# Attention with two buffers of probabilities, the next step's softmax placed inside the block loop, and all normalisation on ScalarE

## The edit

There are two SBUF tiles of probabilities, `probs_even` (896 wide) and `probs_odd` (1024 wide), one for the steps of each parity. Room for the second comes from `wo_hi` and `wo_lo`, which keep 6 slots in place of 8, and from one staging buffer of two slots in place of two; loads of weights and of Wo rows now take turns in it, the conversions of the projection weights stand one step earlier, and those of the Wo rows are at steps 4 and 5 (heads 0 and 1 of the next group) and at step 0 (heads 2 and 3 of the own group) in place of steps 4 to 7. The next step's scores, maxima, inverses, exponentials and normalisations are issued at places inside this step's loop over blocks; the places come from tables by the number of blocks n = i + 1 and by head (place t < n is after block t, places n and later lie behind the loop). VectorE no longer normalises; ScalarE normalises all four heads in every step. The projections run one step further ahead, so that gaps C of step 0 and A and B of step 1 are done ahead of the loop. The four heads of the output product are issued in one piece.

```diff
-SPLIT_UNITS = {2: (0, 1), 3: (2, 3), 4: (4, 5)}
-SPLIT_WO = {4: 0, 5: 1, 6: 2, 7: 3}
+SPLIT_UNITS = {1: (0, 1), 2: (2, 3), 3: (4, 5)}
+SPLIT_WO = {0: ((0, 2), (0, 3)), 4: ((1, 0),), 5: ((1, 1),)}
+STAGED_LOADS = UNITS + R
...
+SCORE_AT = {1: (0, 0, 2, 2), 2: (0, 0, 1, 3), 3: (0, 0, 1, 3), 4: (0, 0, 3, 4), 5: (0, 0, 3, 6), 6: (0, 0, 2, 4), 7: (0, 0, 3, 5), 8: (0, 1, 4, 9)}
+MAX_AT = {1: (0, 0, 1, 1), 2: (0, 0, 2, 2), 3: (0, 0, 3, 3), 4: (1, 2, 3, 4), 5: (0, 2, 4, 5), 6: (1, 1, 3, 5), 7: (0, 2, 4, 6), 8: (3, 3, 5, 9)}
+INV_AT = {1: (2, 2, 2, 3), 2: (1, 2, 2, 4), 3: (0, 1, 4, 4), 4: (2, 3, 4, 4), 5: (3, 4, 5, 5), 6: (2, 5, 7, 7), 7: (3, 4, 8, 8), 8: (4, 4, 8, 9)}
+EXP_AT = {1: (1, 1, 1, 1), 2: (1, 1, 3, 3), 3: (1, 1, 4, 4), 4: (2, 3, 4, 6), 5: (3, 4, 6, 6), 6: (2, 3, 5, 6), 7: (2, 4, 6, 7), 8: (4, 4, 6, 9)}
+NORM_AT = {1: (1, 1, 1, 1), 2: (2, 3, 3, 3), 3: (3, 4, 4, 4), 4: (3, 4, 6, 6), 5: (4, 5, 6, 6), 6: (4, 7, 8, 8), 7: (5, 6, 7, 7), 8: (7, 7, 8, 10)}
+FILL_C_AT = {1: 0, 2: 1, 3: 1, 4: 2, 5: 0, 6: 2, 7: 2, 8: 0}
+TAKE_C_AT = {1: (0, 0), 2: (0, 1), 3: (2, 2), 4: (2, 2), 5: (0, 2), 6: (5, 5), 7: (3, 4), 8: (2, 4)}
+SWAP_AT = {1: (0, 0), 2: (0, 1), 3: (2, 2), 4: (1, 1), 5: (2, 3), 6: (1, 4), 7: (2, 4), 8: (1, 2)}
+COS_C_AT = {1: 0, 2: 0, 3: 2, 4: 2, 5: 4, 6: 2, 7: 4, 8: 2}
...
+def wo_slot(gl, h):
+    return gl % 2 * 2 + h if h < 2 else 2 + h
...
-        wo_hi = sb("wo_hi", [P, 2, R, HID], F32R)
-        wo_lo = sb("wo_lo", [P, 2, R, HID], F32R)
-        w_stage = sb("w_stage", [P, 2, KT, D])
-        wo_stage = sb("wo_stage", [P, 2, HID])
+        wo_hi = sb("wo_hi", [P, 6, HID], F32R)
+        wo_lo = sb("wo_lo", [P, 6, HID], F32R)
+        stage = sb("stage", [P, 2, HID])
...
-        probs = sb("probs", [P, R, S])
+        probs_even = sb("probs_even", [P, R, S - P])
+        probs_odd = sb("probs_odd", [P, R, S])
...
+        def probs_of(ls):
+            return probs_odd if ls % 2 else probs_even
...
+            exp_head(0, 0, 0)
+            exp_head(0, 0, 1)
+            normalise(0, 0, 0)
+            exp_head(0, 0, 2)
+            normalise(0, 0, 1)
+            exp_head(0, 0, 3)
             take_job(0, *ended_job(0, "B"))
             for part in range(2):
                 swap_staged(0, *ended_job(0, "B"), part)
+            normalise(0, 0, 2)
+            normalise(0, 0, 3)
+            take_job(0, *ended_job(1, "A"))
...
+                    def softmax_at(place):
+                        for h in range(R):
+                            if EXP_AT[n][h] == place and not last_step:
+                                exp_head(it, ls + 1, h)
+                        for h in range(R):
+                            if NORM_AT[n][h] == place and not last_step:
+                                normalise(it, ls + 1, h)
+                    c_job = ended_job(ls + 1, "C", final)
+                    late_swap = ended_job(ls + 1, "B", final)
+                    for t in range(n):
                         u, p = turn_local(ls, t, final), block_local(ls, t)
                         act.wait_ge(turned, it * (PAIR * (BLOCKS + 2)) + PRE_TURNS + u + 1)
                         act.wait_ge(block_summed, it * (PAIR * BLOCKS) + p + 1)
                         act.activation(pT_hi[:, p % PT_SLOTS, :], turn_ps[(PRE_TURNS + u) % 2][:, :],
                                        ACT.Copy).then_inc(turn_hi, 1)
                         for part in range(2 if late_swap else 0):
-                            if t == min(i, SWAP_FROM + part):
+                            if t == SWAP_AT[n][part]:
                                 swap_staged(it, *late_swap, part)
-                        if job and t == min(i, C_TAKE):
-                            take_job(it, *job, parts=(0,))
-                        if job and t == min(i, C_TAKE + 1) and job[2] != V_UNIT:
-                            take_job(it, *job, parts=(1,))
+                        if c_job and t == TAKE_C_AT[n][0]:
+                            take_job(it, *c_job, parts=(0,))
+                        if c_job and t == TAKE_C_AT[n][1] and c_job[2] != V_UNIT:
+                            take_job(it, *c_job, parts=(1,))
+                        softmax_at(t)
                     v = v_turn(ls, final)
                     if v:
                         v_turn_hi(it, v[0], v[1])
                     act.wait_ge(block_summed, it * (PAIR * BLOCKS) + block_local(ls, i) + 1 + PT_SLOTS)
                     act.activation(ctx_hi[:], ctx_ps[:, :], ACT.Copy).then_inc(ctx_hi_done, 1)
-                    if final and ls == STEPS - 1:
+                    if last_step:
                         break
-                    act_norm = (ls + 1) % NT >= ACT_NORM
-                    late = 1 in late_heads(ls + 1)
-                    a_job, b_job = ended_job(ls + 1, "A", final), ended_job(ls + 1, "B", final)
-                    exp_head(it, ls + 1, 0)
-                    exp_head(it, ls + 1, 1)
-                    if act_norm:
-                        normalise(it, ls + 1, 0)
+                    a_job, b_job = ended_job(ls + 2, "A", final), ended_job(ls + 2, "B", final)
+                    softmax_at(n)
                     if a_job:
                         take_job(it, *a_job)
-                    exp_head(it, ls + 1, 2)
-                    if act_norm and not late:
-                        normalise(it, ls + 1, 1)
-                    exp_head(it, ls + 1, 3)
-                    if act_norm and late:
-                        normalise(it, ls + 1, 1)
+                    softmax_at(n + 1)
                     if b_job:
                         if b_job[2] == K_UNIT:
                             act.wait_ge(biases_set, it * PAIR + b_job[0] + 1)
                         take_job(it, *b_job)
-                        if (ls + 1) % NT == 0:
-                            for part in range(2):
-                                swap_staged(it, *b_job, part)
+                    softmax_at(n + 2)
...
-            def normalise(it, ls, h):
-                n = it * (STEPS * R) + ls * R + h
-                w = (ls % NT + 1) * P
-                invert(it, ls, h)
-                if ls % NT >= ACT_NORM and h < 2:
-                    return
-                dve.wait_ge(inv_done, n + 1)
-                m = 2 * P if h == R - 1 and has_rest(ls) else w
-                dve.tensor_scalar(probs[:, h, 0:m], probs[:, h, 0:m], row_inv[:, h:h + 1], None, ALU.mult)\
-                    .then_inc(probs_sem(ls, h), 1)
-                if m < w:
-                    dve.tensor_scalar(probs[:, h, m:w], probs[:, h, m:w], row_inv[:, h:h + 1], None, ALU.mult)\
-                        .then_inc(rest_done, 1)
-            def score_part(it, ls, final):
-                row_max(it, ls, 0)
-                if ls % NT < CTX_EARLY:
-                    row_max(it, ls, 1)
-                dve.wait_ge(ctx_hi_done, it * STEPS + ls)
-                lo_part(ctx_lo[:], ctx_ps[:, :], ctx_hi[:]).then_inc(ctx_lo_done, 1)
-                if ls % NT >= CTX_EARLY:
-                    row_max(it, ls, 1)
-                normalise(it, ls, 0)
-                act_norm = ls % NT >= ACT_NORM
-                if not act_norm:
-                    normalise(it, ls, 1)
-                row_max(it, ls, 2)
-                if act_norm:
-                    normalise(it, ls, 1)
-                a_job = ended_job(ls, "A", final)
-                if act_norm:
-                    row_max(it, ls, 3)
-                if a_job and a_job[2] != V_UNIT:
-                    times_cos(it, *a_job)
-                if not act_norm:
-                    row_max(it, ls, 3)
-                normalise(it, ls, 2)
-                normalise(it, ls, 3)
...
+                    def softmax_at(place):
+                        for h in range(R):
+                            if MAX_AT[n][h] == place and not last_step:
+                                row_max(it, ls + 1, h)
+                        for h in range(R):
+                            if INV_AT[n][h] == place and not last_step:
+                                invert(it, ls + 1, h)
+                    c_job = ended_job(ls + 1, "C", final)
+                    for t in range(n):
                         u, p = turn_local(ls, t, final), block_local(ls, t)
                         dve.wait_ge(turn_hi, it * (PAIR * (BLOCKS + 2)) + PRE_TURNS + u + 1)
                         lo_part(pT_lo[:, p % PT_SLOTS, :], turn_ps[(PRE_TURNS + u) % 2][:, :],
                                 pT_hi[:, p % PT_SLOTS, :]).then_inc(turn_lo, 1)
-                        if not in_final:
-                            next_weights(it, ls, t)
-                        if job and t == min(i, C_TAKE + 2) and job[2] != V_UNIT:
-                            times_cos(it, *job)
+                        next_weights(it, ls, t, in_final)
+                        if c_job and t == COS_C_AT[n] and c_job[2] != V_UNIT:
+                            times_cos(it, *c_job)
+                        softmax_at(t)
                     v = v_turn(ls, final)
```

(124 more changed lines are left out.)

74 lines of the change are left out of this document (30 added, 44 removed).

## What the kernel has to compute

```python
def attn(xn):                        # S=1024, HID=512, H=32, G=8, D=128, R=H//G=4
    q, k, v = xn @ Wq + bq, xn @ Wk + bk, xn @ Wv + bv
    ...                              # to heads; rope on q and k
    scores = jnp.einsum('bgrsd,bgtd->bgrst', qg, k) / jnp.sqrt(jnp.float32(D))
    scores = jnp.where(causal[None, None, None], scores, jnp.finfo(scores.dtype).min)
    probs = jax.nn.softmax(scores, axis=-1)
    ctx = jnp.einsum('bgrst,bgtd->bgrsd', probs, v)
    ...
    return ctx @ Wo + bo
x = x + attn(xn) + ffn(xn)           # ffn: router softmax, rank 16, 8 experts
```

## Baseline

| | before |
|---|---|
| time, median of 3 (lowest to highest) | 1106.81 us (1106.61 to 1108.78) |
| span of the profiled execution | 1105.8 us |
| TensorE (PE) busy, share, instructions | 1043.2 us, 94%, 5272 |
| VectorE (DVE) | 834.2 us, 75%, 1640 |
| ScalarE (ACT) | 626.4 us, 57%, 1175 |
| GpSimd (POOL) | 562.9 us, 51%, 440 |
| mean granted TensorE clock | 0.996 |
| chain that ended last | PE 74%, DVE 15%, issue 6%, ACT 3% |

### Its profile

One profiled execution on the slowest core, in us unless ns is written; L12 is line 12 of the kernel. 1 busy time (PEld: TensorE's weight loads), 2 busy tenths in 40 slices (PEclk: granted clock), 3 DMA queues, 4 the chain that ended last, 5 costly groups with the idle time before them and its releaser, 6 DMA issues.

```text
span 1105.8 us, 16928 instructions
## 1 busy us (share of the span) xinstructions
PE 1043.2 (94%) x5272; PEld 836.7 (76%) x5272; DVE 834.2 (75%) x1640; ACT 626.4 (57%) x1175; POOL 562.9 (51%) x440
## 2 busy tenths in 40 slices
PE   6899999999989999999999999999999999999887
PEld 5667887878868787878877788787887878787675
DVE  6988768787767877787776876778777887768765
ACT  3444666556645566456654566555665556655554
POOL 2856644485354754467354664448535574446100
PEclk9999999999999999999999999999999999999999
DMA  6010100011000110001100011000110010000000
GB/s 201 29 29 20 49 29 1 1 30 39 29 3 1 58 36 4 2 20 39 39 1 3 20 49 29 1 1 27 42 29 1 1 58 20 1 11 20 9 21 19
DMA packets 33679, 28.22 MB, mean 26 GB/s; under 512 B 1840, under 2 KB 26928, under 8 KB 33584
## 3 DMA queue, kind: packets, MB, share of 16 engines
q1 hardware_dynamic: 32336, 25.43, 7.4%
q10 hardware_dynamic: 1248, 1.62, 0.4%
HBM read 24.95 MB, written 2.10 MB: 24 GB/s over the span
## 4 chain that ended last, share of the span: by engine, by line
PE 74%; DVE 15%; issue 6%; ACT 3%; DMA 0%; DVEq 0%; ACTq 0%
PE turn L1149 11%; PE ctx L1178 6%; PE proj L1009 6%; PE proj L1011 6%; PE proj L1010 6%; PE ctx L1182 6%; PE ctx L1180 6%; PE score L1037 5%; PE score L1039 5%; PE score L1038 5%; DVE probs L718 4%; PE ctx L981 4%; PE ctx L982 4%; PE ctx L983 4%; DVE neg_max L703 2%
## 5 line engine op out<-in xcount | busy, mean ns | idle before, releaser
L681 DVE TENSOR_TENSOR pT_lo<-turn,pT_hi 128x512 fp32r<-128x512 f32 x288 | 195.7, 689 | 119.8 <-ACT pT_hi L633 116.7
L551 ACT ACTIVATE probs<-score,neg_max 128x128 f32<-128x128 f32 (+7 forms) x256 | 189.6, 741 | 142.6 <-DVE neg_max L703 137.6
L633 ACT ACTIVATE pT_hi<-turn 128x512 fp32r<-128x512 f32 x288 | 168.0, 596 | 146.9 <-PE turn L1149 144.8
L1149 PE MATMUL turn<-ident,probs 128*128 128x128 f32 x1152 | 173.2, 278 | 30.3 <-DVE probs L718 16.4
L703 DVE TENSOR_REDUCE neg_max<-score 128x1 f32<-128x128 f32 (+7 forms) x256 | 194.0, 758 | 8.8
L440 POOL TENSOR_TENSOR rot<-rot,sin_sb 128x512 f32<-128x512 f32 x75 | 103.0, 1373 | 191.6 <-ACT rot L535 191.6
L1149 PEld LDWEIGHTS turn<-ident,probs 128*128 128x128 f32 x1152 | 130.7, 140 | 90.9 <-DVE pT_lo L681 34.5
L1009 PE MATMUL proj<-xT_hi,w_hi 128*128 128x512 f32 x372 | 153.6, 413 | 8.0 <-DVE straight L691 5.7
L437 POOL TENSOR_TENSOR straight<-straight,cos_sb 128x512 f32<-128x512 f32 x30 | 41.6, 1388 | 213.0 <-ACT rot L544 213.0
L1011 PE MATMUL proj<-xT_hi,w_lo 128*128 128x512 f32 x372 | 146.3, 393 | 0.0
L1010 PE MATMUL proj<-xT_lo,w_hi 128*128 128x512 f32 x372 | 146.2, 393 | 0.0
(11 more groups left out here) (96 smaller groups left out, 1900.7 us busy)
## 6 DMA issues: line engine op xcount, KB each, us to landing
wo_stage<-wo SPq DMA_DIRECT2D x32, 256.0 KB, 3.2
w_stage<-wq SPq DMA_DIRECT2D x32, 256.0 KB, 2.8
acc<-x SPq DMA_DIRECT2D x4, 512.0 KB, 6.2
w_stage<-wk SPq DMA_DIRECT2D x8, 256.0 KB, 3.0
w_stage<-wv SPq DMA_DIRECT2D x8, 256.0 KB, 3.4
out<-acc SPq DMA_DIRECT2D x8, 256.0 KB, 2.0
cos_sb<-cos_t ACTq DMA_DIRECT2D x1, 512.0 KB, 6.7
sin_sb<-sin_t ACTq DMA_DIRECT2D x1, 512.0 KB, 7.6
```

The source lines that it names most:

```text
L551: act.activation(probs[:, h, 0:w], score_ps[h % 2][:, b:b + w], ACT.Exp, bias=neg_max[:, h:h + 1], accum_out=row_sum[:, h:h + 1]).then_inc ...
L681: return dve.tensor_tensor(out_lo, src_ps, hi.bitcast(F32), ALU.subtract)
L1149: last = pe.transpose(turn_ps[(PRE_TURNS + u) % 2][:, h * P:(h + 1) * P], probs[:, h, t * P:(t + 1) * P], ident[:])
```

## Timing with the edit

The kernel now needs 3.6% less time.

The changed kernel takes 1068.41 us (median, 1067.45 to 1070.74) against 1107.06 us before: ratio 0.9644, 95% interval 0.9624 to 0.9664. It is 3.6% faster.

A forecast was written before the change was run, and what follows sets the result against it. TensorE was taken to bound the kernel, losing about 4 x 18 = 72 us; some 35 us back from the step borders and 2 us of new waiting gave 1106.8 - 35 + 2 = 1074 us, range 1045 to 1113.

The forecast's parts named there:

- What bounds the kernel: Middle stretch: TensorE bounds the kernel, busy 256.5 of 266 us, with some 18 us of each 266 lost.
- The size: Whole kernel: some 35 us of TensorE's losses come back and 2 us of new waiting is added, giving 1074 us.
- 72 us loss: TensorE's losses over the whole kernel, put at about 4 x 18 us, of which some 35 us were expected back.
- The half: The part of TensorE's 72 us of losses expected back over the kernel: some 35 us.
- the attribution: Border between two steps: the gain, some 35 us, comes from taking the next step's softmax latency off it.
- the border's latency: Between two steps TensorE waits for the next step's softmax, with VectorE's normalisations of 1.89 and 1.37 us last.
- The burden: ScalarE takes over 192 normalisations, an estimated 140 us, going from 626 to about 767 us, still under TensorE.
- the 135: VectorE's forecast relief: it loses 192 normalisations of 703 ns and their kin, 135 us.
- The rival: In blocks, ScalarE's softmax work delays turn-buffer copies; TensorE stalls about 1 us in 64 steps: about 1125 us; slower 0.25.

## Looking back

### Why the prediction was right in direction and size, and where its reasoning missed

**The cause of the outcome.** The kernel became 3.6% faster (1107.06 to 1068.41 us) because the next step's scores and softmax are done while TensorE still works through this step's blocks, so that at a step's start the probabilities lie ready; TensorE's waits for normalised probabilities fell from 17.6 us to 1.2. As the kernel is scheduled, it pays only because ScalarE normalises them and the projections run a step further ahead. The runs that take out one part each show it: with everything but the interleaving the kernel took 1147.5 us, with everything but ScalarE's normalisation 1110.7 us (1120.8 with VectorE's normalisations at ScalarE's later places), and with everything but the lead 1245.4 us. The first of these overstates the part of the interleaving, since 33.9 us of it are a wait for projections that comes from the lead in the old order. ScalarE's normalisation put alone into the kernel before took 1114.3 us, 0.5% more than before, and the lead and the buffers with neither of the others 1159.1 us. The interleaving was not run without the other two. So in these runs each of the three parts was needed, and the 39 us can't be shared out among them.

**What bounds the kernel: right.** It was said that TensorE, 96% busy in the middle of the old kernel, still lost some 9 us in each group, because at 0.23 us for a 128x512 matmul and 0.44 us for four transposes its work comes to less than its time. The changed kernel does the same 5272 matmuls, and a group takes 126.5 us where it took 131.0. Part of the loss was hidden inside busy time: time in which TensorE is not busy fell by 21.9 us, the span by 40.

**The size: close, and partly by luck.** About half of a 72 us loss was expected back, 35 us, for a time of 1074 us. The half had no row behind it. The timeline gives 33.6 us in the first seven groups and 8.4 us in the last, less 1.9 us for the longer start: 40 us. In the first seven that is about half of the 9 us that each was said to lose. The last group was counted like the others and gave back almost twice as much, as it has no projections to put into the border.

**The step that failed: the attribution.** The forecast's sum took all of the gain from the border's latency and counted the move of the normalisation as a burden on ScalarE that costs little. The burden was sized well enough: ScalarE's normalisations took 125.8 us more where 140 was forecast, and VectorE's busy time fell by 157.1 us where 135 was forecast, because the 135 left out a second group of normalisations of 24.1 us. But the move was more than a burden, it was a condition. With the interleaving, the staging and the lead all kept and only the normalisation back on VectorE, nothing was gained (1110.7 us, ratio 1.0024, interval 1.0013 to 1.0036). VectorE was busy for 73% of that span, no more than before the change. So it was not full; what counts is its queue, which runs in order, and in the interleaved kernel entries of it stand ahead of something that TensorE needs soon. The list of waits has TensorE idle 22.0 us for VectorE's read of a projection's PSUM tile, against 8.2 in the changed kernel, 11.6 us for the low part of `ctx`, against 5.9, and 9.5 us for normalised probabilities, against 1.2.

Two more runs divide the 42 us in part. Adding 111 us of VectorE work that nobody waits for to the changed kernel cost 15 us (1083.3 us). At nearly equal VectorE time, letting the probabilities depend on its queue cost 11.5 us more; that was measured with VectorE's normalisations cut to their first 128 columns (1094.8 us). Normalising whole rows again cost the last 16 us, with 34 us more of VectorE's time and with probabilities that are handed over later; which of the two it was is open. The Trainium skill, page Perfetto Trace Analysis, section Optimizing Scalar/DVE Operations, says that offloading some work to ScalarE may make sense if VectorE is saturated. Here the move was worth 42 us with VectorE at 73%, once the softmax stood in the loop. In the kernel whose softmax stood at the border it cost 0.5% (1109.0 to 1114.3 us on one chip), all of it in the last group, which took 128.7 us where it had taken 120.3.

**A step that was left out: the lead.** The forecast did not speak of the projections' running a step further ahead. An interleaved score reads its queries a step earlier; without the lead TensorE was idle for 34.7 us waiting for GpSimd's rope, among other waits, in a kernel of 1245.4 us. That run also had later normalisations, moved Wo rows and a mean granted clock of 0.956, so its distance is no price of the lead.

**The rival: did not occur.** It was feared that ScalarE's exponentials and normalisations, in order ahead of the copies out of the two turn buffers, would stall TensorE for 1 us a step and bring the time to 1125 us. ScalarE's busy time did rise, to 730.2 us (767 was forecast). Yet TensorE's waits for the parts of the turned blocks that come from these copies (`pT_lo`, in the turns and in the products with V) sum to 1.3 us, against 13.3 before, its waits for normalised probabilities to 1.2 us, and ScalarE holds 4% of the chain.

**What stays open.** How much of the 42 us is VectorE's waiting for GpSimd (below) was not separated. The run with VectorE's normalisation kept the places of the changed kernel's scores, maxima and exponentials; places chosen anew for it were not tried, so 42 us is the price of the move back in this order, not in the best one. The buffers and the staging were not varied by themselves.

### What to carry to other kernels

When a latency is taken off a border by stringing its work through a loop, look at the queue that the strung work joins, not at its busy share alone. With VectorE 73% busy in both, the kernel took 1110.7 us where the probabilities passed through VectorE's queue and 1083.3 us where they did not. Which engine's queue can bear the work was found by running it, not from the busy shares: ScalarE, 69% busy, could. Check too which inputs the work now reads earlier. Test the parts of such a change together and by leaving one out at a time: ScalarE's normalisation alone looked like a loss.

### What the runs showed of the hardware

VectorE's normalisation of one and the same shape, 128x128 from SBUF to SBUF, took anything from 0.27 to 1.38 us. The two rows of these instructions, in the run with VectorE's normalisations cut short to 128 columns (1094.8 us), give minimum/median/maximum in ns, and a piece of its timeline follows (start us, duration us, engine):

```profile
L736 DVE TENSOR_SCALAR probs_odd<-probs_odd,row_inv x96: 267/286/1331, 78.5 to 1074.0; 128x128 f32<-128x128 f32 x96
L736 DVE TENSOR_SCALAR probs_even<-probs_even,row_inv x92: 268/542/1380, 87.9 to 1056.1; 128x128 f32<-128x128 f32 x92
```

```profile
469.78 1.35 POOL L464 TENSOR_TENSOR qT_lo<-straight,qT_hi 128x512 fp32r<-128x512 f32 x1
469.90 1.31 DVE L736 TENSOR_SCALAR probs_odd<-probs_odd,row_inv 128x128 f32<-128x128 f32 x1
...
471.93 0.29 DVE L736 TENSOR_SCALAR probs_odd<-probs_odd,row_inv 128x128 f32<-128x128 f32 x1
```

The one that starts 0.12 us behind a GpSimd operation of 1.35 us lasts until 0.08 us after that one's end; the next, with GpSimd idle, takes 0.29 us. The whole timeline of this run says the same. Of the 59 such normalisations that it lists one by one, 21 took over 0.4 us, and all 21 began while a GpSimd operation ran; of the 38 that took at most 0.29 us one did. That is why cutting the columns saved 34 us and not 75: much of these instructions' time was waiting. The Trainium skill, page SBUF — State Buffer, section Who interferes with whom, says that a VectorE `tensor_scalar` in a two-port mode contends with GpSimd for a shared port pair, that whichever issues first has the pair for its whole instruction while the other is blocked, and that `tensor_reduce` never contends on this chip. The traces agree with both as far as they go: the maxima over 128x384 added to VectorE in the run of 1083.3 us took 0.53 to 0.55 us in all 17 cases in which they began during a GpSimd operation, and those over 128x512 took 0.67 to 0.69 us with and without one.
